# Hyena transform kernel: even part accumulated onto the odd part in PSUM, one VectorE operation of each fold replaced

## The chip, the cores and the metric

The kernel runs on one core of one Trainium2 chip, as one launch. The metric is the device time of that launch in microseconds, the median of repeated runs.

## The reference, cut to what matters

One block of a model with adaptive layer norm, B = 4 batches, L = 512 tokens, D = 128 channels. The change lies in the attention half, a Hyena operator: two rounds of a long convolution of the value with a filter, each followed by a gate.

```python
h = _layernorm(x) * (1 + ca) + sa
res = depthwise_conv3(h @ w_in.T + b_in)          # x[:, 0], x[:, 1] and v
filt = hyena_filter(...)                          # [ORDER = 2, D, L]
for n in range(ORDER):
    v_fft = rfft(v, n=2 * L); h_fft = rfft(filt[n], n=2 * L)
    y = irfft(v_fft * h_fft, n=2 * L)[..., :L]
    v = y * x[:, n]
x = x + ga * (v @ w_out.T + b_out)
# then layer norm, routing of 6 of 32 experts, the experts and a shared one, and the second residual
```

## The kernel before, in words

All work is written by hand as five instruction streams (TensorE, VectorE, ScalarE, GpSimd, SyncE), each in a fixed order, that meet only at counting semaphores. An instruction behind a waiting one on its engine waits too.

**The stages.** Up to about 40 us of the span the kernel loads, normalises, projects and makes the filter in time. Then comes the transform stage, up to about 120 us: the filter's transform, and four steps s = 0 to 3. A step handles two batches (`step_batches`: batches 0 and 1 in even steps, 2 and 3 in odd ones) in one of the two rounds (n = s // 2). After it come the output projection, the second norm and the routing, and from about 150 us on the experts.

**A transform.** The 512 frequencies are held as NK = 2 blocks (kt = 0, 1) of 128 pairs: a pair is a frequency and its mirror. For one block TensorE multiplies the DFT matrices (`fwd_hi`, `fwd_lo`) with the odd tokens and, separately, with the even tokens (`forward`, L1008). Each product is three passes of hi and lo halves (`three`, L960). A parity is 2 parts (cosine, sine) by 2 tiles of tokens by 3 passes = 12 matmuls of 256 columns, so a `forward` has 24. The odd part goes to one PSUM bank and the even part to another. ScalarE copies the odd part to SBUF (`copy_odd`, L506), and VectorE makes even minus odd and even plus odd of it (`fold`, L752, its two operations L757 and L758): these are the values at the mirror frequency and at the frequency. In a step, VectorE multiplies them with the filter's spectra (`multiply_spectra`, L790 and L791) and adds the products (`add_products`, L798 and L799, semaphore `y_done`). GpSimd forms sums and differences (L422, L423), ScalarE rounds them to the hi half (`split_spectra`, L533) and GpSimd subtracts for the lo half (L427, semaphore `y_lo_done`). TensorE transforms back (`back`, L1067, 24 matmuls for each of two batches), and VectorE multiplies with the gate (`gate`, L805, which waits for `inv_mm`) to give the next `v`.

**Order on each engine.** TensorE runs filter block 0, the transposes of step 0's tokens (`to_tokens`, L1050), filter block 1, the two forwards of step 0, the transposes and two projections (L1005) for step 1, then for s = 1 to 3: transposes and two projections (from s = 2 on), the forwards of block 0 and 1, and the backs of step s - 1. The forward of block kt in step s waits for `y_done` of the same block of step s - 1, since that is when its banks come free (block 1 of step 0 waits for `filt_done`, L772, instead). VectorE runs, in step s: fold of block 0, multiply, add, fold of block 1, the two gates of step s - 1, multiply, the lo halves of the next step's tokens (`split_tokens`, L778), add, and the outer taps of two projections (`outer_taps`, L747 and L749); steps 0 and 1 place the token split and the taps a little differently. ScalarE runs, in steps 2 and 3: the hi halves of the tokens (L516), the two projections' middle taps (L489), `split_spectra` of the last block of step s - 1, `copy_odd` of block 0, `copy_odd` of block 1, `split_spectra` of block 0. In step 1 `copy_odd` of block 0 stands ahead of `split_spectra`. A copy waits for its odd matmuls and, since there is one `odd` buffer, for the fold before it (`folded_done`).

After step 3, `attention_out` (L1092) waits for `y_done` of the last block, and VectorE's residual (L812) waits for that.

Of the kernel before, what the change touches and what calls it, by code (L numbers as in the profile page):

```python
# [35 lines left out]
P = 128  # L36
# [45 lines left out]
def build(nc, io, out):  # L82
    ctx = ExitStack()
    with ctx:
# [6 lines left out]
        def overlay(region, *groups):  # L91

            got, most = {}, 0
            for group in groups:
                with ExitStack() as inner:
                    words = 0
                    for name, shape, dt in group:
# [6 lines left out]
        GATE_BANKS, UP_BANKS = (0, 1, 4), (2, 3, 5)  # L104
        FILTER_ODD, FILTER_EVEN = (7, 3), (6, 2)
        STEP_ODD, STEP_EVEN = (5, 3), (4, 2)
        banks = ctx.enter_context(nc.psum_tensor("bank", [P, 8, 512], F32))
# [48 lines left out]
            [("y_hi", [P, SLOTS, 2, 2 * HW], F32R), ("y_lo", [P, SLOTS, 2, 2 * HW], F32R), ("gap", [P, 16], F32),  # L156
             ("odd", [P, 2 * HW], F32)],
            [("silu_g", [P, USLOTS, L], F32), ("act", [P, USLOTS, L], F32),
# [68 lines left out]
        w_hi_done, w_lo_done = sem("w_hi_done"), sem("w_lo_done")  # L227
        v_t, tok_hi_done, tok_lo_done, odd_mm, even_mm, odd_copied, folded_done, prod_done = (
            sem(n) for n in ("v_t", "tok_hi_done", "tok_lo_done", "odd_mm", "even_mm", "odd_copied", "folded_done",
                             "prod_done"))  # L230
# [227 lines left out]
        def _(act_e):  # L458
# [46 lines left out]

            def copy_odd(q, bank_odd):  # L506

                act_e.wait_ge(odd_mm, q + 1)
                if q:
                    act_e.wait_ge(folded_done, 2 * q)  # L510
                sc.activation(odd[:], bank_odd[:], ACT.Copy).then_inc(odd_copied, 1)

# [5 lines left out]

            copy_odd(0, bank[FILTER_ODD[0]])
            for b in range(HB):  # L520
                split_tokens(0, b)
            copy_odd(1, bank[FILTER_ODD[1]])
            for q in range(EARLY_CHUNKS):
# [11 lines left out]
            for s in range(STEPS):  # L535
                if s >= 2:
                    for b in step_batches(s):
                        split_tokens(s, b)
                    for m in step_projections(s):
                        project(m)  # L540
                if s == 1:
                    copy_odd(NK + NK * s, bank[STEP_ODD[0]])
                if s:
                    split_spectra(NK * s - 1)
                if s != 1:
                    copy_odd(NK + NK * s, bank[STEP_ODD[0]])
                if s == 0:
                    for b in step_batches(1):
                        split_tokens(1, b)
                copy_odd(NK + NK * s + 1, bank[STEP_ODD[1]])  # L550
                if s < 2:
                    for m in step_projections(s):
                        project(m)
                split_spectra(NK * s)
                if s < STEPS - 1:
                    split_weights(2 + s)
# [98 lines left out]
        def _(dve):  # L655
# [95 lines left out]

            def fold(q, first_bank):  # L752

                folded = banks[:, first_bank:first_bank + 2]
                dve.wait_ge(even_mm, q + 1)
                dve.wait_ge(odd_copied, q + 1)
                ve.tensor_tensor(folded[:, 1], folded[:, 0], odd[:], ALU.subtract).then_inc(folded_done, 1)  # L757
                ve.tensor_tensor(folded[:, 0], folded[:, 0], odd[:], ALU.add).then_inc(folded_done, 1)  # L758
                dve.wait_ge(folded_done, 2 * q + 2)

            def rotate(kt):

                folded = banks[:, FILTER_EVEN[kt]:FILTER_EVEN[kt] + 2]
                two = lambda a: a.rearrange("p (n d) -> p n d", n=ORDER)
# [16 lines left out]
            def multiply_spectra(s, kt):  # L781

                n, q = s // 2, NK * s + kt
                folded = banks[:, STEP_EVEN[kt]:STEP_EVEN[kt] + 2]
                shape = [P, 2, 2 * HB, D]
                tiles = lambda a: a.rearrange("p i (r d) -> p i r d", d=D)
                f = lambda a: a[:, n, 2 * kt:2 * kt + 2].unsqueeze(2).to_broadcast(shape)
                if s:
                    dve.wait_ge(even_odd_done, 2 * (q - NK) + 2)
                ve.tensor_tensor(tiles(y[:, kt]), tiles(folded), f(filt_c), ALU.mult)  # L790
                ve.tensor_tensor(tiles(folded), tiles(folded), f(filt_s), ALU.mult).then_inc(prod_done, 1)  # L791

            def add_products(s, kt):

                dve.wait_ge(prod_done, NK * s + kt + 1)
                quarter = lambda a: a.rearrange("p side (i c) -> p (side i) c", i=2)
                dst, src = quarter(y[:, kt]), quarter(banks[:, STEP_EVEN[kt]:STEP_EVEN[kt] + 2])
                ve.tensor_tensor(dst[:, 0:4:3], dst[:, 0:4:3], src[:, 1:3], ALU.subtract)  # L798
                ve.tensor_tensor(dst[:, 1:3], dst[:, 1:3], src[:, 0:4:3], ALU.add).then_inc(y_done, 1)  # L799
# [65 lines left out]
            for kt in range(NK):  # L865
                if kt:
                    dve.wait_ge(filt_done, 2 * kt)
                fold(kt, FILTER_EVEN[kt])
                rotate(kt)
            dve.wait_ge(filt_done, 2 * NK)  # L870
            dve.wait_ge(ga_done, B)
            for s in range(STEPS):
                for kt in range(NK):
                    if NK * s + kt:
                        dve.wait_ge(y_done, NK * s + kt)
                    fold(NK + NK * s + kt, STEP_EVEN[kt])

# [79 lines left out]
        def _(pe):  # L957
            te = nc.tensor

            def three(dst, stat, mov, start, stop):  # L960

                (sh, sl), (mh, ml) = stat, mov
                te.matmul(dst, sl, mh, start=start, stop=False)  # L963
                te.matmul(dst, sh, ml, start=False, stop=False)  # L964
                return te.matmul(dst, sh, mh, start=False, stop=stop)  # L965

# [40 lines left out]

            def forward(even, odd_bank, kt, moving):  # L1008

                for par, dst, done in ((1, odd_bank, odd_mm), (0, even, even_mm)):  # L1010
                    for part in range(2):
                        for j in range(NK):
                            last = three(dst[:, part * HW:(part + 1) * HW],
                                         halves(fwd_hi, fwd_lo, slice(None), par, j, part, slice(kt * P, (kt + 1) * P)),
                                         moving(par * NK + j), j == 0, j == NK - 1)
                    last.then_inc(done, 1)

# [17 lines left out]

            def filter_forward(kt):
                forward(bank[FILTER_EVEN[kt]], bank[FILTER_ODD[kt]], kt, lambda t: (h_hi[:, t], h_lo[:, t]))

# [15 lines left out]
            def step_forward(s):  # L1054

                b = step_batches(s)[0]
                pe.wait_ge(tok_lo_done, HB * (s + 1))
                for kt in range(NK):
                    if s:
# [3 lines left out]
                    else:  # L1063
                        pe.wait_ge(v_done, B)
                    forward(bank[STEP_EVEN[kt]], bank[STEP_ODD[kt]], kt, lambda t: (tok_hi[:, t, b:b + HB], tok_lo[:, t, b:b + HB]))

# [56 lines left out]

            filter_forward(0)
            to_tokens(0)
            filter_forward(1)
            step_forward(0)
# [141 lines left out]
```

## Time and profile before

| what | us |
|---|---|
| median of 3 runs | 326.07 |
| the three runs | 326.07, 323.09, 326.11 |
| the profiled execution, its own time | 324.68 |
| its span | 322.9 |
| VectorE busy | 266.3 |
| TensorE busy | 260.3 |
| GpSimd busy | 181.5 |
| ScalarE busy | 153.8 |

The profiled execution took 324.68 us, of which the span from the first to the last instruction is 322.9; the other 1.8 us lie around it. Busy times are those of the instruction rows of one engine, and they overlap those of the others.

### The profile page before, as it was taken

The page shows a single profiled execution, that of the slowest core. Times are in us where ns is not written, and L with a number is a line of the kernel's source. Part 1 is how long each engine was busy: PE and PEld are TensorE (multiplying, and loading weights), DVE is VectorE, ACT ScalarE, POOL GpSimd, SP SyncE. Part 2 cuts the span into 40 slices and gives each one's busy share as a digit, 9 for nine tenths or more (in the row PEclk, how much of TensorE's full clock was granted, in tenths as well). Part 3 has the DMA queues.
Part 4 walks back from the last instruction along what each step waited for, and adds up shares of the span by engine and source line. Part 5 has one row for each costly group of instructions (what it writes and reads, how often), then busy time and mean ns, then how long its engine had stood idle before and what let it go on. Part 6 is the DMA issues. An engine that isn't in the chain of part 4 may idle for free.

```text
span 322.9 us, 4367 instructions
## 1 busy us (share of the span) xinstructions
PE 260.3 (81%) x1258; PEld 208.1 (64%) x1258; DVE 266.3 (82%) x547; ACT 153.8 (48%) x273; POOL 181.5 (56%) x136
## 2 busy tenths in 40 slices
PE   3464793969898945568759989979789999999993
PEld 3241393858696934567538867748468888788871
DVE  3899599699989887785899957899987988789880
ACT  1352723255626212563457585444365555565551
POOL 0598004086386879250365478446386586677762
PEclk9999979698999998597986999999999999999999
DMA  7990003000001010301622235329228554345401
GB/s 214 302 383 4 0 2 97 0 0 3 0 7 46 4 47 2 96 0 42 186 87 78 78 87 123 98 85 159 66 53 165 126 163 126 105 128 141 120 33 32
DMA packets 17994, 28.17 MB, mean 87 GB/s; under 512 B 3155, under 2 KB 7828, under 8 KB 17462
## 3 DMA queue, kind: packets, MB, share of 16 engines
q1 hardware_dynamic: 17398, 23.73, 28.0%
q0 software_dynamic: 576, 4.19, 3.3%
q8 instruction: 9, 0.15, 0.2%
q14 instruction: 11, 0.09, 0.1%
HBM read 26.61 MB, written 1.31 MB: 86 GB/s over the span
## 4 chain that ended last, share of the span: by engine, by line
DVE 33%; POOL 25%; issue 19%; PE 10%; ACT 4%; DMA 4%; SPq 2%; POOLq 1%; DVEq 0%; ACTq 0%
POOL act_lo L446 23%; DVE y L790 3%; DVE bank L791 2%; DVE xhat L713 2%; PE bank L963 2%; PE bank L964 2%; PE bank L965 2%; DVE act L927 2%; DMA x<-in_x 2%; DVE bank L758 2%; DVE y L799 2%; DVE angle L721 2%; DVE act L923 2%; SPq L335 1%; DMA w_stage<-in_w_experts 1%
## 5 line engine op out<-in xcount | busy, mean ns | idle before, releaser
L446 POOL TENSOR_TENSOR act_lo<-act,act_hi 128x512 fp32r<-128x512 f32 x68 | 99.3, 1475 | 67.6 <-ACT act_hi L618 67.6
L927 DVE TENSOR_TENSOR act<-pair_weights,act 128x512 f32<-128x512 f32 x64 | 67.0, 1046 | 7.1 <-DMA pair_weights<-comb_rows 2.5
L618 ACT ACTIVATE act_hi<-act 128x512 fp32r<-128x512 f32 x68 | 42.8, 629 | 39.6 <-DVE act L927 39.3
L963 PE MATMUL bank<-tok_hi,w_lo 128*128 128x512 f32 (+1 forms) x136 | 56.5, 416 | 2.9 <-DVE act L927 2.9
L923 DVE TENSOR_TENSOR act<-bank,silu_g 128x512 f32<-128x512 f32 x64 | 43.9, 686 | 16.9 <-PE bank L965 8.3
L964 PE MATMUL bank<-tok_lo,w_hi 128*128 128x512 f32 (+1 forms) x136 | 54.7, 402 | 0.0
L631 ACT ACTIVATE silu_g<-bank 128x512 f32<-128x512 f32 x68 | 40.3, 593 | 30.2 <-PE bank L965 30.1
L965 PE MATMUL bank<-tok_hi,w_hi 128*128 128x512 f32 (+1 forms) x136 | 54.5, 400 | 0.0
L963 PE MATMUL bank<-act_hi,w_lo 128*128 128x512 f32 x68 | 28.9, 424 | 7.3 <-POOL act_lo L446 7.3
L963 PEld LDWEIGHTS bank<-tok_hi,w_lo 128*128 128x128 f32 x136 | 26.4, 194 | 11.1 <-DVE act L927 5.3
L965 PEld LDWEIGHTS bank<-tok_hi,w_hi 128*128 128x128 f32 x136 | 26.3, 193 | 6.3
L964 PEld LDWEIGHTS bank<-tok_lo,w_hi 128*128 128x128 f32 x136 | 26.3, 194 | 5.3
L404 POOL TENSOR_TENSOR w_lo<-w_stage,w_hi 128x768 fp32r<-128x768 f32 (+1 forms) x9 | 16.2, 1808 | 22.3 <-ACT w_hi L504 22.3
L963 PE MATMUL bank<-tok_hi,fwd_lo 128*128 128x256 f32 x64 | 20.1, 315 | 10.4 <-DVE filt_s L772 5.4
L965 PE MATMUL bank<-act_hi,w_hi 128*128 128x512 f32 x68 | 27.1, 398 | 0.0
L964 PE MATMUL bank<-act_lo,w_hi 128*128 128x512 f32 x68 | 26.9, 395 | 0.0
L422 POOL TENSOR_TENSOR even_odd<-y 128x512 f32<-128x512 f32 x8 | 10.3, 1291 | 27.9 <-DVE y L799 27.7
L963 PEld LDWEIGHTS bank<-act_hi,w_lo 128*128 128x128 f32 x68 | 12.9, 190 | 16.0 <-POOL act_lo L446 13.3
L533 ACT ACTIVATE y_hi<-even_odd 128x512 fp32r<-128x512 f32 x16 | 10.1, 632 | 25.4 <-POOL even_odd L422 20.8
L963 PEld LDWEIGHTS bank<-tok_hi,fwd_lo 128*128 128x128 f32 x64 | 13.7, 214 | 13.2 <-DVE filt_s L772 5.6
L996 PE MATMUL bank<-ident,xhat 128*128 128x128 f32 x32 | 7.9, 393 | 15.5 <-ACT xhat L565 9.7
L427 POOL TENSOR_TENSOR y_lo<-even_odd,y_hi 128x512 fp32r<-128x512 f32 x16 | 20.2, 1288 | 0.0
(151 smaller groups left out, 569.1 us busy)
## 6 DMA issues: line engine op xcount, KB each, us to landing
pair_weights<-comb_rows SPq DMA_DIRECT2D x128, 128.0 KB, 3.1
w_stage<-in_w_experts SPq DMA_DIRECT2D x8, 384.0 KB, 3.2
x<-in_x SPq DMA_DIRECT2D x4, 256.0 KB, 4.8
fwd_hi<-in_fwd_hi POOLq DMA_DIRECT2D x1, 1024.0 KB, 7.8
fwd_lo<-in_fwd_lo POOLq DMA_DIRECT2D x1, 1024.0 KB, 9.5
inv_hi<-in_inv_hi POOLq DMA_DIRECT2D x1, 1024.0 KB, 11.5
inv_lo<-in_inv_lo POOLq DMA_DIRECT2D x1, 1024.0 KB, 13.4
out<-x SPq DMA_DIRECT2D x4, 256.0 KB, 2.4
```

The lines of the kernel that those rows point to most:

```text
L404: gp.tensor_tensor(w_lo[:, a:z], w_stage[:, q % 2, 0:z - a], w_hi[:, a:z].bitcast(F32), ALU.subtract).then_inc(w_lo_done, 1)
L422: gp.tensor_tensor(even_odd[:, 0], y[:, kt, 0], y[:, kt, 1], ALU.add).then_inc(even_odd_done, 1)
L427: gp.tensor_tensor(y_lo[:, slot(s, kt), par], even_odd[:, par], y_hi[:, slot(s, kt), par].bitcast(F32), ALU.subtract).then_inc(y_lo_done, 1)
L446: gp.tensor_tensor(act_lo[:, half_slot(u)], act[:, u % USLOTS], act_hi[:, half_slot(u)].bitcast(F32), ALU.subtract).then_inc(act_lo_done, 1)
L533: sc.activation(y_hi[:, slot(s, kt), par], even_odd[:, par], ACT.Copy).then_inc(y_hi_done, 1)
L618: sc.activation(act_hi[:, half_slot(u)], act[:, u % USLOTS], ACT.Copy).then_inc(act_hi_done, 1)
L631: sc.activation(silu_g[:, u % USLOTS], bank[GATE_BANKS[u % USLOTS]][:], ACT.Silu).then_inc(silu_done, 1)
L923: ve.tensor_tensor(act[:, u % USLOTS], bank[UP_BANKS[u % USLOTS]][:], silu_g[:, u % USLOTS], ALU.mult).then_inc(gated_done, 1)
L927: ve.tensor_tensor(act[:, u % USLOTS], pair_weights[:, u % WSLOTS], act[:, u % USLOTS], ALU.mult).then_inc(act_done, 1)
L963: te.matmul(dst, sl, mh, start=start, stop=False)
L964: te.matmul(dst, sh, ml, start=False, stop=False)
L965: return te.matmul(dst, sh, mh, start=False, stop=stop)
```

## The change

- `forward` handles one parity at a time and writes both into one bank. Only the very first matmul of the odd pass starts the bank anew; the even pass accumulates onto what the odd pass left.
- Since ScalarE must read the odd part before the even part is added to it, TensorE waits for `odd_copied` ahead of each even pass.
- In a step TensorE issues odd block 0, odd block 1, even block 0, even block 1. In the filter's transform each block's odd and even pass still follow each other.
- `fold` has one operation: the difference, as -2 times the odd copy plus the sum, written to the second bank. The sum stays where TensorE left it.
- `odd` has two buffers, so a copy waits for the fold two before it, and in step 0 the copy of block 1 stands ahead of the token split on ScalarE.

```diff
         GATE_BANKS, UP_BANKS = (0, 1, 4), (2, 3, 5)
-        FILTER_ODD, FILTER_EVEN = (7, 3), (6, 2)
-        STEP_ODD, STEP_EVEN = (5, 3), (4, 2)
+        FILTER_SUM, STEP_SUM = (6, 2), (4, 2)
         banks = ctx.enter_context(nc.psum_tensor("bank", [P, 8, 512], F32))
...
             [("y_hi", [P, SLOTS, 2, 2 * HW], F32R), ("y_lo", [P, SLOTS, 2, 2 * HW], F32R), ("gap", [P, 16], F32),
-             ("odd", [P, 2 * HW], F32)],
+             ("odd", [P, 2, 2 * HW], F32)],
             [("silu_g", [P, USLOTS, L], F32), ("act", [P, USLOTS, L], F32),
...
 
-            def copy_odd(q, bank_odd):
+            def copy_odd(q, sum_bank):
 
                 act_e.wait_ge(odd_mm, q + 1)
-                if q:
-                    act_e.wait_ge(folded_done, 2 * q)
-                sc.activation(odd[:], bank_odd[:], ACT.Copy).then_inc(odd_copied, 1)
+                if q >= NK:
+                    act_e.wait_ge(folded_done, q - NK + 1)
+                sc.activation(odd[:, q % NK], bank[sum_bank][:], ACT.Copy).then_inc(odd_copied, 1)
 
...
 
-            copy_odd(0, bank[FILTER_ODD[0]])
+            copy_odd(0, FILTER_SUM[0])
             for b in range(HB):
                 split_tokens(0, b)
-            copy_odd(1, bank[FILTER_ODD[1]])
+            copy_odd(1, FILTER_SUM[1])
             for q in range(EARLY_CHUNKS):
...
                 if s == 1:
-                    copy_odd(NK + NK * s, bank[STEP_ODD[0]])
+                    copy_odd(NK + NK * s, STEP_SUM[0])
                 if s:
                     split_spectra(NK * s - 1)
                 if s != 1:
-                    copy_odd(NK + NK * s, bank[STEP_ODD[0]])
+                    copy_odd(NK + NK * s, STEP_SUM[0])
+                copy_odd(NK + NK * s + 1, STEP_SUM[1])
                 if s == 0:
                     for b in step_batches(1):
                         split_tokens(1, b)
-                copy_odd(NK + NK * s + 1, bank[STEP_ODD[1]])
                 if s < 2:
...
 
-            def fold(q, first_bank):
-
-                folded = banks[:, first_bank:first_bank + 2]
-                dve.wait_ge(even_mm, q + 1)
+            def fold(q, sum_bank):
+
+                folded = banks[:, sum_bank:sum_bank + 2]
+                dve.wait_ge(sum_mm, q + 1)
                 dve.wait_ge(odd_copied, q + 1)
-                ve.tensor_tensor(folded[:, 1], folded[:, 0], odd[:], ALU.subtract).then_inc(folded_done, 1)
-                ve.tensor_tensor(folded[:, 0], folded[:, 0], odd[:], ALU.add).then_inc(folded_done, 1)
-                dve.wait_ge(folded_done, 2 * q + 2)
+                ve.scalar_tensor_tensor(folded[:, 1], odd[:, q % NK], -2.0, folded[:, 0],
+                                        ALU.mult, ALU.add).then_inc(folded_done, 1)
+                dve.wait_ge(folded_done, q + 1)
 
             def rotate(kt):
 
-                folded = banks[:, FILTER_EVEN[kt]:FILTER_EVEN[kt] + 2]
+                folded = banks[:, FILTER_SUM[kt]:FILTER_SUM[kt] + 2]
                 two = lambda a: a.rearrange("p (n d) -> p n d", n=ORDER)
...
                     dve.wait_ge(filt_done, 2 * kt)
-                fold(kt, FILTER_EVEN[kt])
+                fold(kt, FILTER_SUM[kt])
                 rotate(kt)
...
                         dve.wait_ge(y_done, NK * s + kt)
-                    fold(NK + NK * s + kt, STEP_EVEN[kt])
+                    fold(NK + NK * s + kt, STEP_SUM[kt])
 
...
 
-            def three(dst, stat, mov, start, stop):
+            def three(dst, stat, mov, start, stop, onto=False):
 
                 (sh, sl), (mh, ml) = stat, mov
-                te.matmul(dst, sl, mh, start=start, stop=False)
-                te.matmul(dst, sh, ml, start=False, stop=False)
-                return te.matmul(dst, sh, mh, start=False, stop=stop)
+                te.matmul(dst, sl, mh, start=start, stop=False, skip_group_check=onto)
+                te.matmul(dst, sh, ml, start=False, stop=False, skip_group_check=onto)
+                return te.matmul(dst, sh, mh, start=False, stop=stop, skip_group_check=onto)
 
...
 
-            def forward(even, odd_bank, kt, moving):
-
-                for par, dst, done in ((1, odd_bank, odd_mm), (0, even, even_mm)):
-                    for part in range(2):
-                        for j in range(NK):
-                            last = three(dst[:, part * HW:(part + 1) * HW],
-                                         halves(fwd_hi, fwd_lo, slice(None), par, j, part, slice(kt * P, (kt + 1) * P)),
-                                         moving(par * NK + j), j == 0, j == NK - 1)
-                    last.then_inc(done, 1)
+            def forward(sum_bank, kt, par, moving):
+
+                for part in range(2):
+                    for j in range(NK):
+                        last = three(bank[sum_bank][:, part * HW:(part + 1) * HW],
+                                     halves(fwd_hi, fwd_lo, slice(None), par, j, part, slice(kt * P, (kt + 1) * P)),
+                                     moving(par * NK + j), par == 1 and part + j == 0, j == NK - 1, par == 0 or part == 1)
+                last.then_inc(odd_mm if par else sum_mm, 1)
 
...
 
-            def filter_forward(kt):
-                forward(bank[FILTER_EVEN[kt]], bank[FILTER_ODD[kt]], kt, lambda t: (h_hi[:, t], h_lo[:, t]))
+            def filter_forward(kt, par):
+                if par == 0:
+                    pe.wait_ge(odd_copied, kt + 1)
+                forward(FILTER_SUM[kt], kt, par, lambda t: (h_hi[:, t], h_lo[:, t]))
 
...
                 pe.wait_ge(tok_lo_done, HB * (s + 1))
+                tokens = lambda t: (tok_hi[:, t, b:b + HB], tok_lo[:, t, b:b + HB])
                 for kt in range(NK):
...
                         pe.wait_ge(v_done, B)
-                    forward(bank[STEP_EVEN[kt]], bank[STEP_ODD[kt]], kt, lambda t: (tok_hi[:, t, b:b + HB], tok_lo[:, t, b:b + HB]))
+                    forward(STEP_SUM[kt], kt, 1, tokens)
+                for kt in range(NK):
+                    pe.wait_ge(odd_copied, NK + NK * s + kt + 1)
+                    forward(STEP_SUM[kt], kt, 0, tokens)
 
...
 
-            filter_forward(0)
+            filter_forward(0, 1)
+            filter_forward(0, 0)
             to_tokens(0)
-            filter_forward(1)
+            filter_forward(1, 1)
+            filter_forward(1, 0)
             step_forward(0)
```

## Rows read from the trace of the kernel before

**Rows 1.** The page: busy time of each engine, and its chain by engine.

```profile
PE 260.3 (81%) x1258; PEld 208.1 (64%) x1258; DVE 266.3 (82%) x547; ACT 153.8 (48%) x273; POOL 181.5 (56%) x136
...
DVE 33%; POOL 25%; issue 19%; PE 10%; ACT 4%; DMA 4%; SPq 2%; POOLq 1%; DVEq 0%; ACTq 0%
```

**Rows 2.** Groups by line, 40 to 120 us: operations of the fold, and nearest kind.

```profile
L757 DVE TENSOR_TENSOR bank<-bank,odd 128x512 f32<-128x512 f32 x10 | 7.0, 697 | 2.2 <-ACT odd L511 2.1
L758 DVE TENSOR_TENSOR bank<-bank,odd 128x512 f32<-128x512 f32 x10 | 6.9, 690 | 0.0
L749 DVE SCALAR_TENSOR_TENSOR gates<-bank,cols,gates 128x511 f32<-128x511 f32 x8 | 6.0, 750 | 0.3
```

**Rows 3.** The chain that ended last, 103 to 122 us: start, us, what.

```profile
104.40 0.61 DVE y L799
...
105.08 1.30 POOL even_odd L422
...
108.20 0.59 ACT odd L511
...
108.91 0.10 DVE bank L757
...
110.24 1.23 DVE y L790
...
115.29 1.29 DVE v L805 x2
```

**Rows 4.** Timeline of TensorE, step 3: forwards, then backs of step 2.

```profile
103.86 0.39 PE L963 MATMUL bank<-tok_hi,fwd_lo 128*128 128x256 f32 x1 [0.99 <-DVE tok_lo L778]
...
109.50 0.28 PE L965 MATMUL bank<-tok_hi,fwd_hi 128*128 128x256 f32 x1
...
115.26 0.28 PE L965 MATMUL bank<-inv_hi,y_hi 128*128 128x256 f32 x1
```

**Rows 5.** Timeline of all engines, filter transform, 41 to 49 us.

```profile
41.83 0.41 PE L963 MATMUL bank<-h_hi,fwd_lo 128*128 128x256 f32 x1
...
42.07 0.60 ACT L511 ACTIVATE odd<-bank 128x512 f32<-128x512 f32 x1 [2.09 <-PE bank L965]
...
47.10 0.69 DVE L757 TENSOR_TENSOR bank<-bank,odd 128x512 f32<-128x512 f32 x1
```

**Rows 6.** Timeline of TensorE, forwards of steps 0 and 1.

```profile
56.81 0.58 PE L963 MATMUL bank<-tok_hi,fwd_lo 128*128 128x256 f32 x1 [5.41 <-DVE filt_s L772]
...
61.88 0.31 PE L965 MATMUL bank<-tok_hi,fwd_hi 128*128 128x256 f32 x1
...
70.94 0.39 PE L963 MATMUL bank<-tok_hi,fwd_lo 128*128 128x256 f32 x1 [1.90 <-DVE y L799]
...
75.03 0.41 PE L965 MATMUL bank<-tok_hi,fwd_hi 128*128 128x256 f32 x1
...
82.76 0.28 PE L965 MATMUL bank<-inv_hi,y_hi 128*128 128x256 f32 x1
```

**Rows 7.** Timeline of VectorE, steps 0 and 1.

```profile
56.79 0.70 DVE L757 TENSOR_TENSOR bank<-bank,odd 128x512 f32<-128x512 f32 x1
...
63.35 1.29 DVE L778 TENSOR_TENSOR tok_lo<-bank,tok_hi 128x512 fp32r<-128x512 f32 x2 [2.86 <-ACT tok_hi L516]
...
73.68 0.69 DVE L757 TENSOR_TENSOR bank<-bank,odd 128x512 f32<-128x512 f32 x1
...
82.81 1.29 DVE L805 TENSOR_TENSOR v<-bank,gates 128x512 f32<-128x512 f32 x2
```

**Rows 8.** Busy time in stretches around step 1, with PEclk, the granted clock.

```profile
core 0: us, PE busy (x) PEld busy (x) DVE busy (x) ACT busy (x) POOL busy (x), PEclk, DMA share, GB/s
...
68.70:71.00 2.30, 0.40 (x4) 0.20 (x3) 2.27 (x4) 1.65 (x3) 2.23 (x2) 1.00 0.00 0
...
72.00:75.50 3.50, 3.50 (x19) 3.50 (x18) 3.43 (x6) 1.70 (x3) 3.50 (x4) 0.52 0.02 5
```

More of the change, by code:

```diff
@@ L227, in build @@
         w_hi_done, w_lo_done = sem("w_hi_done"), sem("w_lo_done")
-        v_t, tok_hi_done, tok_lo_done, odd_mm, even_mm, odd_copied, folded_done, prod_done = (
-            sem(n) for n in ("v_t", "tok_hi_done", "tok_lo_done", "odd_mm", "even_mm", "odd_copied", "folded_done",
+        v_t, tok_hi_done, tok_lo_done, odd_mm, sum_mm, odd_copied, folded_done, prod_done = (
+            sem(n) for n in ("v_t", "tok_hi_done", "tok_lo_done", "odd_mm", "sum_mm", "odd_copied", "folded_done",
                              "prod_done"))
@@ L783, in multiply_spectra @@
                 n, q = s // 2, NK * s + kt
-                folded = banks[:, STEP_EVEN[kt]:STEP_EVEN[kt] + 2]
+                folded = banks[:, STEP_SUM[kt]:STEP_SUM[kt] + 2]
                 shape = [P, 2, 2 * HB, D]
@@ L796, in add_products @@
                 quarter = lambda a: a.rearrange("p side (i c) -> p (side i) c", i=2)
-                dst, src = quarter(y[:, kt]), quarter(banks[:, STEP_EVEN[kt]:STEP_EVEN[kt] + 2])
+                dst, src = quarter(y[:, kt]), quarter(banks[:, STEP_SUM[kt]:STEP_SUM[kt] + 2])
                 ve.tensor_tensor(dst[:, 0:4:3], dst[:, 0:4:3], src[:, 1:3], ALU.subtract)
```

## The prediction

> **What bounds the kernel now.** I read the page first: VectorE is the busiest engine (266.3 us, 82% of the span) and has the largest share of the chain, but a third of it only [rows 1]. So the question is what sets each stage, and for this change that is the transform stage, 40 to 120 us. The groups by line give what the fold costs: ten differences of 697 ns and ten sums of 690 ns, with 2.1 us of VectorE waiting for ScalarE's odd copy ahead of them [rows 2]. The chain of waits through step 3 is the view that decides. It runs from VectorE's add (L799, ends at 105.01), over GpSimd's two operations from 105.08 on and ScalarE's rounding of them, to the odd copy (108.20 to 108.79), to VectorE's fold at 108.91 [rows 3]. The reader is to see that in steps 2 and 3 VectorE already stands idle for a copy that is late: not because its odd part is late, but because it is queued on ScalarE behind the rounding of the block before. TensorE's own timeline shows the cover: it starts the forwards at 103.86 and goes on without a gap through both forwards (109.50) and both backs of the step before (115.26), while that copy is being waited for [rows 4]. TensorE doesn't need the copy before. Afterwards it does.
>
> The stages after 120 us are started by the last add of step 3 and are not touched, so I take a delay of the transform stage as a delay of the whole, one for one.
>
> **Unit prices.** A full-clock matmul of 256 columns comes every 0.12 us (47 spacings from 103.86 to 109.50) [rows 4], so 12 take 1.44 and 24 take 2.88. At half clock it is 0.22 (23 spacings from 56.81 to 61.88) [rows 6], so 12 take 2.64. The fold costs 108.91 to 110.24 = 1.33 us [rows 3]. The new operation has a tensor operand, a constant and two operations, as L749 has, which takes 750 ns [rows 2]; with 0.04 for its completion 0.79, so 0.54 is saved for each of ten folds, 5.4 in all. The bounds: at L758's 690 ns it saves 0.60; at worst the operation costs as much as the pair and saves nothing. I take 0.54, as L749 is the same kind and nearly the same size.
>
> **Filter transform.** Even block 0 started at 41.83; now it waits for the copy, which ended at 42.67 [rows 5]: 0.9 later, and with it the transposes of the tokens, their rounding and the lo halves that VectorE makes just ahead of the fold at 47.10. The first fold comes about 0.9 later and two folds save 1.1: the filter is ready 0.2 us earlier, at 56.6 instead of 56.8. Block 1's wait has room, as VectorE has eight more operations (`rotate`) to do on block 0 first.
>
> **Step 0.** Before, both parities of block 0 were done by 51.4 (56.81 less the wait of 5.41), ahead of the 5.41 us in which TensorE waited for the filter's VectorE work [rows 6]. Now even block 0 stands behind odd block 1, which needs that same filter work. From 56.6 at half clock: odd block 1 to 59.2, even block 0 to 61.8, its result at 62.1, against a fold at 56.79 before. VectorE had 2.86 us of slack here, as it waited for the next tokens until 63.35 [rows 7]. Now the single operation (0.8) and the multiply (2.4) end at 65.3: 1.95 late. The fold of block 1 gives back 0.54, so block 1's `y_done` is 1.4 late.
>
> **Step 1.** Odd block 1 waits for that `y_done`: it started at 70.94 [rows 6] and starts at 72.3. Even block 0 follows it, where before it had been done in front of it. At about the clock of before (0.52 from 72.0 to 75.5 [rows 8]) the odd pass ends at 74.9 and even block 0 at 76.6, so the difference of block 0 starts at 76.8, against 73.68 [rows 7]: 3.1 late, of which the two folds of the step give back 0.54 each. TensorE ends even block 1 at 78.0 and needs from there to the end of the backs what it needed before, 75.03 to 82.76 = 7.7 [rows 6], so the second gate of step 0 starts at 86.0 instead of 83.45 (half of the pair at 82.81 [rows 7]): 2.5 late, and that passes on to the multiply.
>
> **Steps 2 and 3, each.** Count from the last add of the step before (105.01). The copy lands 3.78 later, as before; the second copy is right behind it. TensorE, done with both odd passes after 2.9 us from 103.86, waits some 2 us. Even block 0 takes 3.9 to 5.3 and its difference starts at about 5.55, where the fold started at 3.90. Even block 1 ends at 6.8, the 48 matmuls of the backs at 12.5, and the second gate starts at 12.7. Before, the gates started at 115.29 and the second at 115.94, which is 10.93 [rows 3]. TensorE had finished just under it, at 115.54 [rows 4]. So the step becomes 1.8 longer, although VectorE's own work in it is 1.1 shorter: the wait moves from a copy that VectorE alone needed to one that TensorE's whole row of 72 matmuls stands behind. Two steps: 3.6.
>
> Sum at the clock of before: 2.5 + 3.6 = 6.1 us late.
>
> **The clock.** In step 1 the rows show a fall: TensorE, after 1.90 us of idle behind the forward of block 0 [rows 6] (busy 0.40 of 2.30 between 68.70 and 71.00), was granted 0.52 from 72.0 to 75.5 [rows 8], that is 1.2 GHz for nearly all of it. In steps 2 and 3 it stayed at 1.00, with one gap of 0.99 [rows 4]. The change puts there the pattern of step 1 and slightly worse: 1 us idle, 2.9 busy, 2.2 idle. I expect a half-clock stretch of the same 3.5 us behind it, on the even passes and the backs, which now set the end of the step. Such a stretch holds 16 matmuls instead of 29: 13 by 0.12 = 1.5 us. Two steps: 3.0.
>
> By the Trainium skill (TensorE: Matmul & The Clock Gate, in its table under "Why this matters for your kernels") it is only idle gaps longer than any that I work out for steps 2 and 3 that throw TensorE back in the middle of a kernel. By that rule the last term is nothing and the sum stays at 6.1 us; the row of step 1, which fell after a gap of 1.90, speaks against taking it as a limit.
>
> Sum: 6.1 + 3.0 = 9.1. Against the profiled execution's own time, 324.68: 333.8 us. That execution lies 1.4 below the median of 326.07 and inside its runs; I leave the forecast at 333.8.
>
> **Rivals.**
> - *The clock doesn't fall in steps 2 and 3, or in one of them only.* For it: the gap of 0.99 there left it whole before [rows 4]. Against it: step 1. Time 324.68 + 6.1 = 330.8 (332.3 with one fall). This is also what the rule above gives.
> - *The clock falls for longer.* In step 1 the idle time before odd block 1 grows from 1.90 to about 3.1 us, and a second stretch behind the first would hit even block 1 and the backs: 1.5 more, and 1.5 for a stretch elsewhere. 336.8.
> - *The waits cost less than I count.* If the clock is whole in step 1 too, odd block 1 and even block 0 end 2.4 earlier there, and nothing falls later: 324.68 + 3.7 = 328.4.
> - *VectorE sets every step, and the change gains.* If the sum were in PSUM whenever VectorE comes to the fold, ten folds of 0.54 would be saved: 319.3. It decides from the point where the copies land some 1.8 us earlier. For it: VectorE is busy 3.43 of 3.50 us in the stretch from 72.0 on [rows 8]. Against it: the copies of steps 2 and 3 wait for GpSimd's work, which waits for VectorE's last add [rows 3], and the change moves none of that.
>
> That the change doesn't do what it says I hold for unlikely; it leaves out no matmul.
>
> **How the numbers follow.** The forecast, with both falls: 0.45. No or one fall: 0.32. Longer falls: 0.12. Whole clock and small waits: 0.07. VectorE sets it: 0.04 (and less than that for anything lower). A measurement of this kernel tells about 1% from no change, 3.3 us. The first three are slower by more than that, and so is half of the fourth: 0.91. Within 1%: 0.06. Faster by more: 0.03. The range reaches from the fourth case, 328.4, to just past the third, 337.5; what it leaves out is the gain and a saving of nothing in the new operation, which would add up to 5.
>
> **What the profile would show.** Right: one operation for each fold of about 0.75 us; a gap of about 2 us on TensorE between the odd and even passes of steps 2 and 3, released by the ScalarE copy; VectorE idle ahead of the difference in every step, for TensorE; VectorE idle ahead of the second gate; the granted clock near 0.5 behind the gaps; step 0's first difference at about 62 instead of 56.8; the first residual at about 131.5 instead of 122.4. Wrong: copies that start when their odd pass ends, a TensorE without gaps in steps 2 and 3, a clock that stays at 1.00 there, or a delay at 122 us that is no longer there at the end of the span.

## The result, and the profile after

The changed kernel took 331.43 us in the median (330.78 to 334.28), beside 326.09 for the kernel before: a ratio of 1.0211, with a 95% interval from 1.0161 to 1.026. It is slower, by 2.1%, or 6.9 us of 326; whether by more or less than 2% the interval leaves open. The ratio goes by means (331.98 and 325.09 us) and leaves out one execution of before, 328.1 us, that was in a slower state; the medians lie only 5.3 us apart. The profiled execution of the changed kernel has a span of 329.4 us, 6.5 more than before.

VectorE did lose ten operations, and is 6 us less busy; its share of the chain went from 33% to 27%, and TensorE's from 10% to 18% [rows 1]. From the page:

```profile
span 329.4 us, 4356 instructions
...
PE 262.7 (80%) x1258; PEld 209.6 (64%) x1258; DVE 260.3 (79%) x537; ACT 153.9 (47%) x273; POOL 182.0 (55%) x136
...
DVE 27%; POOL 24%; PE 18%; issue 18%; DMA 4%; ACT 4%; SPq 2%; POOLq 1%; DVEq 0%; ACTq 0%
```

The groups by line of the transform stage, one for the fold and one for the kind of operation that priced it [rows 2]:

```profile
L756 DVE SCALAR_TENSOR_TENSOR bank<-odd,bank 128x512 f32<-128x512 f32 x10 | 6.9, 694 | 12.8 <-PE bank L964 12.7
L748 DVE SCALAR_TENSOR_TENSOR gates<-bank,cols,gates 128x511 f32<-128x511 f32 x8 | 6.0, 749 | 0.3
```

The single operation takes 694 ns, and VectorE now waits 12.8 us for TensorE ahead of it, where it had waited 2.2 for the copy [rows 2]. What it gained in work (ten times 690 ns) it lost again in waiting, twice over if the 3.8 us ahead of the gates are counted. Where from is seen in the list of who waits for whom, 39 to 123 us (total us, times, longest):

```profile
DVE bank L756 <- PE bank L964: 12.7, 4, 4.9
...
PE bank L962 <- ACT odd L510: 5.1, 4, 1.9
...
DVE v L804 <- PE bank L964: 3.8, 3, 2.1
```

TensorE waits for the copies; VectorE waits for TensorE, both at the difference and at the gates (L804). None of the three is in the list of before.

Step 3 on TensorE's timeline, which had gone without a gap from 103.86 to 115.54 [rows 4]:

```profile
111.21 0.28 PE L964 MATMUL bank<-tok_hi,fwd_hi 128*128 128x256 f32 x1
113.34 0.39 PE L962 MATMUL bank<-tok_hi,fwd_lo 128*128 128x256 f32 x1 [1.85 <-ACT odd L510]
```

And the same step in the chain of waits; it takes the way of before up to the copy, and then goes over TensorE to the gate, instead of straight to VectorE [rows 3]:

```profile
108.93 0.61 DVE y L798
109.61 1.30 POOL even_odd L421
110.90 1.25 POOL even_odd L422
...
112.71 0.59 ACT odd L510
113.34 0.39 PE bank L962
...
122.23 0.69 DVE v L804
```

The timeline of VectorE gives the landmarks of all four steps [rows 7]:

```profile
61.00 0.70 DVE L756 SCALAR_TENSOR_TENSOR bank<-odd,bank 128x512 f32<-128x512 f32 x1 [4.89 <-PE bank L964]
...
75.54 0.69 DVE L756 SCALAR_TENSOR_TENSOR bank<-odd,bank 128x512 f32<-128x512 f32 x1 [1.73 <-PE bank L964]
...
84.60 0.69 DVE L804 TENSOR_TENSOR v<-bank,gates 128x512 f32<-128x512 f32 x1 [0.43 <-PE bank L964]
...
104.17 0.70 DVE L804 TENSOR_TENSOR v<-bank,gates 128x512 f32<-128x512 f32 x1 [2.12 <-PE bank L964]
...
122.23 0.69 DVE L804 TENSOR_TENSOR v<-bank,gates 128x512 f32<-128x512 f32 x1 [1.24 <-PE bank L964]
```

These can't be set beside the old ones as they are, since this execution reached the filter's first forward matmul at 38.91 and the one of before at 40.14, in code that the change doesn't touch. Counted from that matmul:

| landmark, us from the filter's first forward matmul | before | after | late | as predicted |
|---|---|---|---|---|
| first fold of the filter | 6.96 | 8.75 | 1.8 | 0.9 |
| first fold of step 0 | 16.65 | 22.09 | 5.4 | 5.3 |
| odd block 1 of step 1 starts | 30.80 | 32.06 | 1.3 | 1.4 |
| first fold of step 1 | 33.54 | 36.63 | 3.1 | 3.1 |
| second gate, in step 1 | 43.27 | 45.69 | 2.4 | 2.5 |
| second gate, in step 2 | 59.51 | 65.26 | 5.75 | 5.8 |
| second gate, in step 3 | 75.75 | 83.32 | 7.6 | 9.1 |
| first residual | 82.26 | 89.83 | 7.6 | 9.1 |
| from there to the end of the span | 200.5 | 200.7 | 0.2 | 0 |

(Of before, the second gate is the start of its pair and 0.60.) The whole of the loss is in the transform stage, 7.6 us; the stages behind it pass it on; and the earlier start hides 1.2 of it in this execution: 7.57 + 0.16 - 1.23 = 6.5.

The granted clock (PEclk, the third number from the end; 1.00 is 2.4 GHz and 0.50 is 1.2) fell in step 1, as it had before the change, and in step 2, behind the gap, but not in step 3, behind the same gap. Busy time in stretches:

```profile
core 0: us, PE busy (x) PEld busy (x) DVE busy (x) ACT busy (x) POOL busy (x), PEclk, DMA share, GB/s
...
71.00:74.00 3.00, 3.00 (x14) 3.00 (x15) 2.74 (x4) 0.63 (x1) 2.86 (x3) 0.50 0.00 0
...
92.00:93.70 1.70, 0.00 (x0) 0.00 (x0) 0.79 (x2) 1.15 (x4) 1.70 (x2) 1.00 0.00 0
93.80:97.20 3.40, 3.40 (x19) 3.40 (x20) 0.99 (x2) 0.39 (x1) 3.03 (x2) 0.61 0.02 5
...
113.30:122.20 8.90, 8.86 (x72) 8.66 (x72) 5.74 (x7) 1.11 (x2) 5.72 (x6) 1.00 0.16 46
```

### The profile page after: what moved, and what is told of

It reads as the page before. It is cut to its first block, busy times and chain, and to the rows that moved or that the text cites. A ratio compares the mean times of both kernels' runs of the same rounds, so it can differ in the third digit from the quotient of the medians.

```text
span 329.4 us, 4356 instructions
## 1 busy us (share of the span) xinstructions
PE 262.7 (80%) x1258; PEld 209.6 (64%) x1258; DVE 260.3 (79%) x537; ACT 153.9 (47%) x273; POOL 182.0 (55%) x136
## 3 DMA queue, kind: packets, MB, share of 16 engines
HBM read 26.61 MB, written 1.31 MB: 85 GB/s over the span
## 4 chain that ended last, share of the span: by engine, by line
DVE 27%; POOL 24%; PE 18%; issue 18%; DMA 4%; ACT 4%; SPq 2%; POOLq 1%; DVEq 0%; ACTq 0%
POOL act_lo L445 23%; PE bank L962 5%; PE bank L964 4%; PE bank L963 4%; DVE xhat L712 2%; DVE act L926 2%; DVE y L789 2%; DMA x<-in_x 2%; DVE bank L790 2%; DMA w_stage<-in_w_experts 2%; DVE angle L720 2%; DVE act L922 1%; SPq L334 1%; DVE newton L682 1%; PE bank L1025 1%
## 5 line engine op out<-in xcount | busy, mean ns | idle before, releaser
L926 DVE TENSOR_TENSOR act<-pair_weights,act 128x512 f32<-128x512 f32 x64 | 65.9, 1029 | 6.7 <-DMA pair_weights<-comb_rows 2.1
L962 PE MATMUL bank<-tok_hi,fwd_lo 128*128 128x256 f32 x64 | 21.0, 328 | 14.5 <-DVE y L798 4.4
L964 PE MATMUL bank<-tok_hi,fwd_hi 128*128 128x256 f32 x64 | 19.9, 310 | 0.0
```

The lines of the kernel that those rows point to most:

```text
L926: ve.tensor_tensor(act[:, u % USLOTS], pair_weights[:, u % WSLOTS], act[:, u % USLOTS], ALU.mult).then_inc(act_done, 1)
L962: te.matmul(dst, sl, mh, start=start, stop=False, skip_group_check=onto)
L964: return te.matmul(dst, sh, mh, start=False, stop=stop, skip_group_check=onto)
```

## The experiments

The theory: TensorE's even passes wait for copies that ScalarE makes late (steps 2 and 3), and stand behind an odd pass that is late itself (steps 0 and 1); the clock adds to it; the accumulation and the single operation do no harm. "The stage" below is the time from the filter's first forward matmul to the first residual, 82.3 us before the change and 89.8 after it. Diffs are against the changed kernel.

**Two banks and two operations again, with the new order and all waits.** Does the accumulation itself cost anything?

```diff
-                sc.activation(odd[:, q % NK], bank[sum_bank][:], ACT.Copy).then_inc(odd_copied, 1)
+                sc.activation(odd[:, q % NK], bank[sum_bank + 1][:], ACT.Copy).then_inc(odd_copied, 1)
...
-                ve.scalar_tensor_tensor(folded[:, 1], odd[:, q % NK], -2.0, folded[:, 0],
-                                        ALU.mult, ALU.add).then_inc(folded_done, 1)
-                dve.wait_ge(folded_done, q + 1)
+                ve.tensor_tensor(folded[:, 1], folded[:, 0], odd[:, q % NK], ALU.subtract).then_inc(folded_done, 1)
+                ve.tensor_tensor(folded[:, 0], folded[:, 0], odd[:, q % NK], ALU.add).then_inc(folded_done, 1)
+                dve.wait_ge(folded_done, 2 * q + 2)
...
-                        last = three(bank[sum_bank][:, part * HW:(part + 1) * HW],
+                        last = three(bank[sum_bank + par][:, part * HW:(part + 1) * HW],
...
-                                     moving(par * NK + j), par == 1 and part + j == 0, j == NK - 1, par == 0 or part == 1)
+                                     moving(par * NK + j), j == 0, j == NK - 1)
```

> The changed kernel's order and all its waits, but the odd part goes to its own bank again and VectorE forms both difference and sum (ten sums of 690 ns more). TensorE's waits for the copies are then needed by nobody. Theory (order and waits cost, the accumulation is free, the saved VectorE operation gives back a part): slower than the changed kernel by 1.5 to 2.5 us, ratio 1.026 to 1.029. Rival (the accumulation costs time): not slower than the changed kernel, 1.021 or less. Rival (VectorE's saving is all hidden): equal to it.

Ratio to the kernel before 1.031 (1.0224 to 1.0396), against 1.021 and 1.019 for the changed kernel. Slower, not faster: undoing the accumulation while keeping order and waits wins nothing and loses about 1%. So the accumulation is not what costs, and the saved operation is worth something even here. The trace of the changed kernel agrees: at full clock its accumulating even passes have a matmul every 0.12 us (60.63 to 61.92 us, step 0), as the even passes of before had. The size, about 3 us, is above the 1.5 to 2.5 that I expected, within the intervals.

**The order alone.** The kernel above, and without TensorE's waits for copies (here the diff against the kernel above):

```diff
             def filter_forward(kt, par):
-                if par == 0:
-                    pe.wait_ge(odd_copied, kt + 1)
...
                 for kt in range(NK):
-                    pe.wait_ge(odd_copied, NK + NK * s + kt + 1)
                     forward(STEP_SUM[kt], kt, 0, tokens)
```

> Two banks and the pair of VectorE operations as before the change, and no wait of TensorE for a copy, but TensorE's new order in the steps (odd 0, odd 1, even 0, even 1) and the two odd buffers. It shows what the order costs without the waits. Theory (the order costs in steps 0 and 1, where odd 1 is late, and nearly nothing in steps 2 and 3): stage from the filter's first forward matmul to the first residual 85 to 87.5 us (82.3 before the change, 89.8 after it), ratio 1.011 to 1.016; no gap between odd and even in steps 2 and 3. Rival (all of the cost lies in the waits): ratio 1.00.

Ratio 1.016 (1.0089 to 1.0231), stage 86.2 us: 3.9 more than before the change. The folds show where. The first of step 0 comes 5.1 us later than before, the second gate in step 1 3.9 later, and those in steps 2 and 3 the same 3.9. In step 0 VectorE waits for TensorE, in steps 2 and 3 for the copy alone, as before the change:

```profile
61.45 0.70 DVE L756 TENSOR_TENSOR bank<-bank,odd 128x512 f32<-128x512 f32 x1 [5.12 <-PE bank L964]
...
112.37 0.70 DVE L756 TENSOR_TENSOR bank<-bank,odd 128x512 f32<-128x512 f32 x1 [1.02 <-ACT odd L510]
```

So the order costs all it costs in steps 0 and 1, and TensorE runs through steps 2 and 3 in one go; what is lost there in the changed kernel is the waits' doing. The rival, that it all lies in the waits, fell.

**Step 0 by block**, with its waits:

```diff
                     forward(STEP_SUM[kt], kt, 1, tokens)
+                    if s in (0,):
+                        pe.wait_ge(odd_copied, NK + NK * s + kt + 1)
+                        forward(STEP_SUM[kt], kt, 0, tokens)
                 for kt in range(NK):
+                    if s in (0,):
+                        break
                     pe.wait_ge(odd_copied, NK + NK * s + kt + 1)
```

> The changed kernel, but in step 0 TensorE does each block whole: odd 0, wait for its copy, even 0, then odd 1, wait, even 1. Steps 1 to 3 stay grouped. Theory (the delay comes from TensorE waiting for the copies and from the even pass of block 0 standing behind the late odd pass of block 1): the first difference of step 0 comes at 17 us from the filter's first forward matmul instead of 22.1, and about 1.9 us of the 7.6 lost between that matmul and the first residual come back; ratio to the kernel before about 1.015. Rival (accumulating onto the used bank is itself slow, the order is free): no change, 1.021.

The first fold of step 0 came 16.2 us from the filter's first forward matmul, below the 17 expected, so that delay is gone. But little or nothing of it arrives. The ratio was 1.0176 (1.0104 to 1.0247), which can't be told from 1.021. The stage took 88.65 us, 1.2 less than in the changed kernel's execution above, where 1.9 were expected, and 1.0 more than in a second execution of the changed kernel (87.6, below); so no gain at its end is shown. A likely reason, not tried by itself, is that even block 1 now has its own wait for its copy, at half clock here, and that the transposes of the next tokens stand behind it:

```profile
60.68 0.58 PE L962 MATMUL bank<-tok_hi,fwd_lo 128*128 128x256 f32 x1 [0.69 <-ACT odd L510]
```

The 0.69 us are counted from the end of the matmul before. From start to start (59.58 to 60.68) the two are 0.89 us further apart than neighbours at the same clock, and at full clock 0.85 (43.09 to 44.06 in the second execution of the changed kernel, less 0.12). That is what such a wait costs TensorE when ScalarE is free at once: the copy (0.60) and both handovers. Of the ten waits in the changed kernel only four stop TensorE, in both of its traces: the two in the filter's transform, by 0.69, and the first ones of steps 2 and 3, by 1.85 or 1.86. The other six copies have landed when TensorE comes to them, since the other block's odd pass or the copy's neighbour came in between.

**The copies first**, in steps 2 and 3:

```diff
-                if s:
-                    split_spectra(NK * s - 1)
-                if s != 1:
-                    copy_odd(NK + NK * s, STEP_SUM[0])
-                copy_odd(NK + NK * s + 1, STEP_SUM[1])
...
+                else:
+                    copy_odd(NK + NK * s, STEP_SUM[0])
+                    copy_odd(NK + NK * s + 1, STEP_SUM[1])
+                    split_spectra(NK * s - 1)
```

> The changed kernel, but in steps 2 and 3 ScalarE makes both odd copies ahead of the rounding of the spectra of the step before. Theory (TensorE's wait in these steps is for a copy queued behind the rounding): TensorE goes from the odd into the even passes without the gap of 1.85 us, the second gate no longer waits 2.1 and 1.2 us, no half-clock stretch in step 2; the stage from the filter's first forward matmul to the first residual takes 84 to 85.5 us instead of 89.8 (82.3 before the change); ratio 1.003 to 1.01. Rival (the rounding, now later, delays GpSimd's lo halves and so the backs): the gates wait as long as now, ratio about 1.02.

TensorE had no gap left between the odd and the even passes of these steps, and the stage took 82.0 us, as long as before the change and less than the 84 to 85.5 expected; this execution also had no half-clock stretch in step 1, and the filter's first fold came 1.9 us earlier than in the changed kernel's execution above. The ratio is 1.0087 (1.0043 to 1.013), at the upper end of what was expected. That the second gates would stop waiting was expected too, and missed: they wait 1.25 and 1.23 us, as TensorE's row of 96 matmuls now sets the step where VectorE had:

```profile
99.56 0.69 DVE L808 TENSOR_TENSOR v<-bank,gates 128x512 f32<-128x512 f32 x1 [1.25 <-PE bank L968]
```

By the ratios (1.0087 against 1.021 and 1.019) the place of two copies in ScalarE's order is about half of the change's loss, or somewhat more.

**Work for TensorE in its gaps** (14 matmuls of no use in each of steps 2 and 3):

```diff
                     forward(STEP_SUM[kt], kt, 1, tokens)
+                if s >= 2:
+                    for _ in range(14):
+                        te.matmul(bank[0][:, 0:HW], fwd_hi[:, 1, 0, 0, 0:P], tok_hi[:, 2, b:b + HB], start=True, stop=True)
                 for kt in range(NK):
```

> The changed kernel with 14 more matmuls of 256 columns, of no use, into a free bank between the odd and the even passes of steps 2 and 3, so that TensorE is busy in its gaps of 1.85 us (14 by 0.12 = 1.7 us). Theory on the clock (TensorE's idle gap in step 2 is what brought the half-clock stretch from 94.5 us on, worth about 1.5 us): granted clock 1.00 through steps 2 and 3 and the stage 1.5 us shorter than 89.8; ratio about 1.016. Rival (the clock falls for another reason, or the gap is all that costs): the clock falls as before, ratio 1.021 or a little more.

The gap shrank to 0.23 us, and the clock stayed whole in both steps:

```profile
97.00:100.00 3.00, 3.00 (x26) 3.00 (x27) 1.29 (x2) 0.33 (x1) 3.00 (x2) 1.00 0.03 5
100.00:106.00 6.00, 6.00 (x52) 6.00 (x51) 4.66 (x7) 0.87 (x2) 2.84 (x4) 1.00 0.23 67
...
115.00:124.00 9.00, 8.71 (x72) 8.51 (x72) 5.98 (x8) 1.26 (x3) 5.90 (x6) 1.00 0.16 46
```

The second gate of step 2 waited 1.24 us, as in step 3, instead of 2.12, and the stage took 88.5 us, 1.4 less: that is the size of the half-clock stretch. The time, 1.0191 (1.0095 to 1.0288), doesn't tell it apart, and the next run bears on why.

**The changed kernel again:**

> The changed kernel again, unaltered, beside the others of this call. All theories: ratio 1.017 to 1.025.

Ratio 1.0191 (1.012 to 1.0263). Its profiled execution has a stage of 87.6 us, with no fall in step 2 nor in step 3, behind gaps of 1.86 us, and 6.3 us at half clock in step 1:

```profile
72.00:78.30 6.30, 6.19 (x29) 6.19 (x30) 3.47 (x6) 1.86 (x4) 5.68 (x5) 0.51 0.02 4
...
91.00:123.00 32.00, 26.74 (x204) 24.64 (x204) 23.79 (x32) 11.29 (x23) 21.47 (x17) 1.00 0.09 26
```

So with the same instructions and the same gaps the clock falls in one execution and not in the next. A whole clock in steps 2 and 3 was seen once with the matmuls of no use, and once without them. The traces together say more. The changed kernel (twice) and the one with step 0 by block have six gaps of 1.85 us or more ahead of the even passes of steps 2 and 3; two of them, both in step 2, had a fall behind them. The kernel with two banks and all waits, traced in an execution of 340.0 us, fell behind both of its own. The other six traces (before, the order alone, the copies first, work in the gaps, and the two with both cures) have twelve such steps without the gap, and the granted clock was 1.00 in all of them. So a fall goes with the gap, and the gap doesn't bring one each time.

**Both cures.** The copies first in steps 2 and 3; the copy of step 1's block 0 between ScalarE's two roundings of step 0's block 0, and that of its block 1 ahead of the next rounding; steps 0 and 1 by block:

```diff
-                split_spectra(NK * s)
+                if s == 0:
+                    split_spectra(0, (0,))
+                    copy_odd(4, STEP_SUM[0])
+                    split_spectra(0, (1,))
+                else:
+                    split_spectra(NK * s)
...
                     forward(STEP_SUM[kt], kt, 1, tokens)
+                    if s in (0, 1):
+                        pe.wait_ge(odd_copied, NK + NK * s + kt + 1)
+                        forward(STEP_SUM[kt], kt, 0, tokens)
```

> The changed kernel with both cures: ScalarE makes the odd copies of steps 2 and 3 ahead of the rounding, and that of step 1's block 0 between the two roundings of step 0's block 0 (so that it lands before odd 1 can start), that of block 1 ahead of the next rounding; TensorE does steps 0 and 1 block by block. Theory: what is left of the waits is less than the ten saved operations (6.0 us), stage 79 to 81.5 us against 82.3 before the change, ratio 0.990 to 0.998. Rival (VectorE's saving can't come through, because TensorE then sets steps 2 and 3): ratio 1.00 or more.

Median 324.4 us, ratio 0.996 (0.992 to 1.0): faster than the changed kernel by about 2% and than the one of before by about 0.4%, at the edge of what can be told. In step 1 the even pass of block 0 has moved into the time in which TensorE waits for VectorE, and the wait for `y_done` behind it is down from 2.71 to 0.25:

```profile
69.50 0.58 ACT L510 ACTIVATE odd<-bank 128x512 f32<-128x512 f32 x1
```

```profile
70.13 0.39 PE L970 MATMUL bank<-tok_hi,fwd_lo 128*128 128x256 f32 x1 [0.78 <-ACT odd L510]
...
72.06 0.39 PE L970 MATMUL bank<-tok_hi,fwd_lo 128*128 128x256 f32 x1 [0.25 <-DVE y L806]
```

The stage of the profiled execution was 82.2 us, not the 79 to 81.5 expected; TensorE was at half clock in the filter's transform and in step 0 for longer than before the change, and it now also waited for copies there. Of the 6.0 us of saved VectorE work some 1.3 come through.

**Both cures with two banks and two operations.**

> The kernel with both cures, but with two banks and VectorE's pair of operations, as before the change. Against the kernel with the single operation it shows what the saved operation is worth once the copies are early. Theory: 2 to 3 us slower than that one, ratio 0.998 to 1.003. Rival (the saving is hidden behind TensorE): the same as that one.

Ratio 1.0051 (1.0008 to 1.0094), stage 83.9 us: 0.9% or 3 us slower than with the single operation: the upper end of the difference expected, and a ratio above the one expected. So once the copies are early, ten VectorE operations of 0.60 us are worth about 3 us; the waits and the new orders that make room for leaving them out cost about 1.7 (this kernel against the one before).

**Steps 2 and 3 side by side.** The time from the second gate of one step to that of the next, from the VectorE timeline of each trace (by the operation right behind the gate where both gates are one row), leaves out whatever differed earlier:

| kernel | step 2, us | step 3, us |
|---|---|---|
| before | 16.24 | 16.24 |
| changed, first execution (clock fell in step 2) | 19.57 | 18.06 |
| changed, second execution | 18.06 | 17.94 |
| order alone | 16.25 | 16.23 |
| copies first | 15.93 | 15.91 |
| both cures | 15.91 | 15.93 |
| both cures, two banks and two operations | 15.71 | 15.91 |

The order costs nothing in these steps, and the late copies cost 1.8 us in each. The last two rows show that here the saved operations are worth nothing: VectorE is spared two of 0.60 us in each step, and then waits 1.22 and 1.24 for TensorE at the second gate, where the kernel with two operations waits some 0.1:

```profile
99.52 0.69 DVE L812 TENSOR_TENSOR v<-bank,gates 128x512 f32<-128x512 f32 x1 [1.22 <-PE bank L972]
```

So the rival to both cures, that TensorE then sets steps 2 and 3, holds for those two steps. What the single operation brings comes from the filter's transform and steps 0 and 1: the second gate of step 1 is 43.8 us from the filter's first forward matmul with it, and 45.8 without.

## Why the prediction was right, and where it was not

The forecast of 333.8 us lies 0.7% above the measured 331.43. The direction and the mechanism (the copies' wait and the order that TensorE needs for it) stand, by landmarks and by experiments; the term for the clock doesn't: of its 3.0 us half came in the profiled execution, and none in the second one. By its steps:

- **VectorE's operation.** Taken at 0.79 us from L749, measured 0.73 from start to start (694 ns): 0.60 saved for each, the bound at L758's price. The 0.6 us in ten folds is too little to matter.
- **Filter transform.** The wait was forecast to make the first fold 0.9 late and the filter 0.2 early. The wait cost what was forecast (0.85 to 0.9 by starts), but the first fold was 1.8 late and the filter 0.6 late in the first execution of the changed kernel. Both executions were at half clock in the even pass, but the changed kernel's fell earlier in the odd pass and stayed down over the eight transposes (1.91 us against 1.31). In the second execution, at full clock throughout, the first fold came at 6.83 us. The step was mis-sized by taking the clock of before for granted.
- **Step 0.** The first fold 5.4 late against 5.3, `y_done` of block 1 1.3 against 1.4, and for the reason given; the order alone made the fold 5.1 late. That the sizes fit so well is in part luck. The odd pass started 0.6 late instead of 0.2 early, and the two passes took 4.8 us instead of 5.5, as the clock came back before the end. In the second execution the fold was 3.8 late.
- **Step 1.** 3.1 against 3.1 and 2.4 against 2.5: right in this execution. It holds a half-clock stretch that was taken over from before; in the second execution that stretch was twice as long, and the fold no later than 2.5.
- **Steps 2 and 3.** 1.8 each at full clock; step 3 measured 1.8 (7.57 less 5.75). TensorE's wait there is 1.85 in the row and 2.0 from start to start (111.21 to 113.34, less 0.12), where "some 2 us" stood. With the copies early both steps lose their gap and the 1.8, which shows the cause.
- **The clock.** This term failed: 3.0 us for a fall in each of the steps 2 and 3. The first execution fell in step 2 only (3.3 us for that step, as 1.8 + 1.5 said), the second in neither. The first rival, with no fall or one (330.8 or 332.3 us), is nearer to the median than the forecast. The size of a fall was right; its chance was read from a single event of one execution and entered the sum in full. With two falls behind six such gaps, or four behind eight, the term would have been 1.0 to 1.5.
- **One for one behind the stage.** 200.5 and 200.7 us from the first residual to the end: right.

The chance that was given for a slowdown of more than 1%, 0.91, is 0.925 by its own terms (0.45, 0.32, 0.12 and half of 0.07).

The prediction set beside its term the rule of the Trainium skill (TensorE: Matmul & The Clock Gate, "Why this matters for your kernels"), by which a gap of the size expected in steps 2 and 3 doesn't throw TensorE back in the middle of a kernel. By it the time was 330.8, nearer to the median of 331.43 than the forecast. But the traces don't bear it out as a limit: the clock fell in or behind gaps of 1.90, 1.86 and 2.71 us (before, step 1; changed, steps 2 and 1) and held after 1.85, 1.86 and 2.7 (changed, step 3; its second execution; and step 1 of the kernel with the copies first and of the one with work in the gaps).

The rival that ended on the other side, that VectorE sets every step, failed at the point that the prediction named for it: the copies land when they do because of ScalarE's order. Moving them, and the even passes of steps 0 and 1, brought a time 0.4% below the kernel before, with an interval that just reaches no change; but in steps 2 and 3 none of that rival's saving was to be had, as TensorE sets the step once VectorE is relieved.

## What to carry to other kernels

An operation taken off the busiest engine is not worth its duration where that engine would only wait longer: in steps 2 and 3 it was worth nothing even after the loss had been cured. If leaving it out makes a second engine wait for a third, read what is queued on the third ahead of what it now has to deliver, and what on the second stands behind the wait: here one 0.6 us copy, queued behind a rounding that nobody needed so soon, held back 72 matmuls. Move the delivery first, then make the change; and when passes are regrouped to hide a wait, check each step for a pass that is thereby put behind a late one.

## What was not expected of the hardware

Part of this kernel's scatter comes from places that none of the versions touches. The 16 VectorE operations that normalise the input (L713 of before) took 7.89 us in the profiled execution of before and 6.79 to 10.82 in others, in unchanged code and on the same data:

```profile
14.31 7.89 DVE L713 TENSOR_SCALAR xhat<-x,mv,rstd 128x128 f32<-128x128 f32 x16
```

```profile
14.19 6.80 DVE L712 TENSOR_SCALAR xhat<-x,mv,rstd 128x128 f32<-128x128 f32 x16
```

```profile
15.52 10.82 DVE L712 TENSOR_SCALAR xhat<-x,mv,rstd 128x128 f32<-128x128 f32 x16
```

They are of before, of after, and of the kernel with two banks and all waits. That is 4.0 us between the least and the most, and the filter's first forward matmul came at 38.91 us in the second of these traces and at 42.50 in the third. Behind it the clock gave the same code a stage of 89.8 and of 87.6 us, against an effect of 6.9. Landmarks counted from a common instruction take out what differed ahead of it, and not what the clock does behind it; for that the same stretch has to be compared at the same granted clock, as in the table of steps 2 and 3. What slows the sixteen was not tried.
